# Cross-attention and FFN layer: gating weights one step later, linear weights loaded inside period 0, rows re-laid on the host

### What is the reference?

```python
# x (64, 128, 512), ctx (64, 128, 128): 16 heads of 32 in 4 groups that share keys and values
def xattn(q, k, v, Wc, bc):
    scores = einsum('bghsd,bgtd->bghst', qh, kh) / sqrt(32)
    out = einsum('bghst,bgtd->bghsd', softmax(scores), vh)
    return out.reshape(b, s, 512) @ Wc.T + bc

def ffn(x, w_gating, w_linear):        # w_gating (2, 512, 2048), w_linear (2048, 512)
    gate = gelu(qdot(x, w_gating[0]))  # qdot casts both sides to fp8 e4m3, result bf16
    return qdot(gate * qdot(x, w_gating[1]), w_linear)

x = x + xattn(layernorm(x), ctx, ctx, Wc, bc)
x = x + ffn(layernorm(x), w_gating, w_linear)
```

### What does the change do?

There are three parts. Gating block k is issued in step k + 3 instead of k + 2, and the last one (block 7) in slot 1 of period 0. The linear weights are no longer issued in the last two steps of the fill but in slots 3, 6, 9 and 12 of period 0, one quarter in each, behind `rstd_second`; each quarter has a semaphore of its own, and the first sequence's `down` waits for a quarter just ahead of its use. The host lays the linear weights and the context out so that each partition's row of a transfer is one contiguous piece of HBM.

```diff
             def load_ctx(q):
-                sp.dma_start(ctx_t[q % 2][:], ctx_in[q * R:(q + 1) * R].rearrange("k p d -> p k d")).then_inc(
+                sp.dma_start(ctx_t[q % 2][:], ctx_in[q]).then_inc(
                     ctx_ld[q % 2], 16)
...
             def load_linear(c):
-                pool.dma_start(wl8[:, 4 * c:4 * c + 4, :],
-                               w_linear[512 * c:512 * c + 512, :].rearrange("(m p) d -> p m d", p=P)).then_inc(wl_in, 16)
+                pool.dma_start(wl8[:, 4 * c:4 * c + 4, :], w_linear[:, 4 * c:4 * c + 4, :]).then_inc(wl_in[c], 16)
...
             for j in range(STEPS):
-                if filled(j - 2):
-                    load_gating(j - 2)
+                if j >= 3:
+                    load_gating(j - 3)
...
                 if j >= FILL:
                     rstd_first(j)
-                    load_linear(2 * (j - FILL))
-                    load_linear(2 * (j - FILL) + 1)
             for n in PERIODS:
                 a, b = (n + 2) * R, (n + 1) * R
                 for m in range(MC):
                     if quad(n + 1) and m == 1:
                         attn_low(b + 3)
+                    if n == 0 and m == 1:
+                        load_gating(WB - 1)
...
                     if quad(n + 1) and m in (3, 6, 9, 12):
                         rstd_second(b + m // 3 - 1)
+                        if n == 0:
+                            load_linear(m // 3 - 1)
...
-                    if s == 0:
-                        pe.wait_ge(wl_in, 16 * 4)
+                if s == 0:
+                    pe.wait_ge(wl_in[part], 16)
...
+        if name == "ctx_512":
+            a = np.ascontiguousarray(a.reshape(b // 4, 4, s, dk).transpose(0, 2, 1, 3))
+        if name == "L0_ffn_w_linear":
+            a = np.ascontiguousarray(a.reshape(-1, 128, a.shape[-1]).transpose(1, 0, 2))
```

More of the change, by code:

```diff
@@ L19, in build @@
     NB, S, D = x.shape
-    DK = ctx_in.shape[2]
+    DK = ctx_in.shape[3]
     HD = 32
@@ L26, in build @@
     SCALE = float(HD) ** -0.5
-    HID = w_linear.shape[0]
+    HID = w_linear.shape[1] * P
     KC = D // P
@@ L117, in build @@
         wg_in = [sem(f"wg_in{i}") for i in range(WB)]
-        wl_in = sem("wl_in")
+        wl_in = [sem(f"wl_in{i}") for i in range(4)]
         x_in = [[sem(f"x_in{i}_{k}") for k in range(R)] for i in range(XS)]
@@ L978 @@
         if name == "ctx_512":
-            a = np.ascontiguousarray(a.reshape(b, s, dk // 32, 32).transpose(0, 3, 2, 1))
+            a = np.ascontiguousarray(inputs[name].reshape(b, s, dk // 32, 32).transpose(0, 3, 2, 1))
             arrays[f"in_{name}_turned"] = a
```

### What did one profiled run look like?

How to read it: one execution, slowest core, us unless ns; L and a number is a source line. 1 busy time by engine, 2 the same in 40 slices (tenths; PEclk the granted TensorE clock), 3 DMA queues, 4 the chain that set the end, 5 groups by cost and what they waited for, 6 DMA issues and landing times.

```text
span 1222.9 us, 18610 instructions
## 1 busy us (share of the span) xinstructions
PE 1172.4 (96%) x5917; PEld 589.2 (48%) x5994; DVE 857.3 (70%) x1418; ACT 609.9 (50%) x1058; POOL 290.5 (24%) x405
## 2 busy tenths in 40 slices
PE   2779999999999999999999999999999999999998
PEld 1344545455454544545454454545545454454543
DVE  5777867677676777767677776777777677775532
ACT  1446455554636455554555545455464645545322
POOL 2245222122221223222122221212222222221100
PEclk9989999999999999999999999999999999999999
DMA  8979726355362533525354362535436263440000
GB/s 238 227 182 125 203 76 176 92 148 142 100 191 80 167 104 127 167 90 174 97 149 130 115 173 75 177 104 149 129 108 195 75 174 91 141 144 36 1 35 35
DMA packets 100161, 157.24 MB, mean 129 GB/s; under 512 B 15840, under 2 KB 27104, under 8 KB 99936
## 3 DMA queue, kind: packets, MB, share of 16 engines
q1 hardware_dynamic: 96800, 152.89, 42.8%
q0 software_dynamic: 3264, 3.15, 3.1%
HBM read 97.78 MB, written 50.33 MB: 121 GB/s over the span
## 4 chain that ended last, share of the span: by engine, by line
PE 90%; DMA 3%; SPq 3%; issue 1%; DVE 1%; ACT 1%; POOL 0%; ACTq 0%; DVEq 0%
PE bank L675 18%; PE bank L651 18%; PE bank L659 17%; PE bank L623 14%; PE bank L588 5%; PE bank L600 5%; PE bank L567 5%; PE bank L604 4%; PE bank L528 2%; DMA hi_scratch<-xT_hi 1%; PE bank L635 1%; DMA kraw<-in_ctx_turned 1%; SPq L206 1%; PE bank L575 1%; DMA lo_scratch<-xT_lo 1%
## 5 line engine op out<-in xcount | busy, mean ns | idle before, releaser
L445 ACT ACTIVATE gate<-bank 128x512 bf16<-128x512 f32 x256 | 151.9, 594 | 234.8 <-PE bank L651 233.4
L651 PE MATMUL bank<-xqT,wg 128*128 128x512 bf16 x990 | 257.1, 381 | 1.8
L659 PE MATMUL bank<-xqT,wg 128*128 128x512 bf16 x981 | 255.9, 379 | 1.5
L810 DVE TENSOR_REDUCE negmax<-bank 128x4 f32<-128x512 f32 x256 | 174.4, 690 | 115.0 <-PE bank L567 114.7
L675 PE MATMUL bank<-wl,act_raw 128*128 128x512 fp8e4 x1024 | 250.7, 381 | 0.0
L860 DVE TENSOR_TENSOR act_raw<-bank,gate 128x512 fp8e4<-128x512 f32 x256 | 174.6, 683 | 35.8 <-PE bank L659 28.6
L411 ACT ACTIVATE probs<-bank 128x512 f32<-128x512 f32 x256 | 139.9, 591 | 112.9 <-PE bank L588 112.2
L659 PEld LDWEIGHTS bank<-xqT,wg 128*128 128x128 fp8e4 x1024 | 99.0, 98 | 122.2 <-DVE act_raw L860 4.7
L322 POOL TENSOR_TENSOR attn_lo<-attn,attn_hi 128x512 fp32r<-128x512 f32 x64 | 81.8, 1278 | 303.3 <-ACT attn_hi L425 303.3
L675 PEld LDWEIGHTS bank<-wl,act_raw 128*128 128x128 fp8e4 x1024 | 86.5, 98 | 121.2 <-issue 38.1
L567 PE MATMUL bank<-kbd,xT_hi 128*128 128x512 f32 x256 | 131.9, 519 | 12.2 <-ACT xqT L438 5.8
(11 more groups left out here) (56 smaller groups left out, 1371.7 us busy)
## 6 DMA issues: line engine op xcount, KB each, us to landing
qT<-hi_scratch SPq DMA_DIRECT2D x128, 256.0 KB, 3.9
x_t<-in_x SPq DMA_DIRECT2D x64, 256.0 KB, 3.6
hi_scratch<-xT_hi SPq DMA_DIRECT2D x64, 256.0 KB, 2.0
lo_scratch<-xT_lo SPq DMA_DIRECT2D x64, 256.0 KB, 2.4
kbd<-kT SPq DMA_DIRECT2D x256, 64.0 KB, 3.0
qT<-lo_scratch SPq DMA_DIRECT2D x64, 256.0 KB, 3.4
out<-out_t SPq DMA_DIRECT2D x64, 256.0 KB, 2.0
kraw<-in_ctx_turned SPq DMA_DIRECT2D x192, 64.0 KB, 2.6
```

The costliest lines, as they stand in the source:

```text
L445: nc.scalar.activation(gate[t % 2][:], g_bank[t % 2][:], ACT.Gelu_apprx_tanh).then_inc(gelu_done, 1)
L651: mm = nc.tensor.matmul(g_bank[m % 2][:], wg8[:, m // 2, 0, c, m % 2 * P:(m % 2 + 1) * P], xqT[q % 2][:, c, :], start=(c == 0), stop=(c == ...
L659: mm = nc.tensor.matmul(f_bank[m % 2][:], wg8[:, m // 2, 1, c, m % 2 * P:(m % 2 + 1) * P], xqT[q % 2][:, c, :], start=(c == 0), stop=(c == ...
L810: nc.vector.tensor_reduce(negmax[s % 2][:].rearrange("p (j g) -> p g j", j=J)[:, g, :], b[:].rearrange("p (j t) -> p j t", j=J), AX.X, ALU ...
```

### What were the times without the change?

| | before |
|---|---|
| median of 3 runs | 1224.51 us (1224.13 to 1226.06) |
| profiled execution, its own time | 1224.66 us |
| span in the profile | 1222.9 us |
| TensorE (PE) busy | 1172.4 us, 96% |
| VectorE (DVE) busy | 857.3 us, 70% |
| ScalarE (ACT) busy | 609.9 us, 50% |
| GpSimd (POOL) busy | 290.5 us, 24% |
| hardware DMA queue | 152.89 MB, 42.8% of 16 engines |
| software DMA queue (the feed-forward weights) | 3.15 MB, 3.1% of 16 engines |

### What did the forecast say?

It took TensorE to bound nearly all the span, with transfers and SyncE's issues bounding the fill. Sum: 1224.5 - 2.4 (gating blocks) - 0.6 (context rows) - 0 (linear weights) = 1221.5 us, 8 times in 10 between 1218.4 and 1224.7.

### What happened to the run time?

The edit hardly moved the run time (+0.20%).

| | before | changed |
|---|---|---|
| median | 1225.63 us (1224.13 to 1228.16, 20 runs) | 1228.37 us (1225.20 to 1232.03, 20 runs) |
| ratio to before, 95% interval | | 1.0020 (1.0012 to 1.0027) |
| profiled execution, its own time | 1224.66 us | 1229.68 us |
| span in the profile | 1222.9 us | 1227.9 us |

The changed kernel is slower by 0.2%. The two profiled executions differ by 5.0 us of span, more than the medians do (2.7 us), so the trace shows a slower than middling execution of the changed kernel.

What follows compares the result with a forecast made beforehand.

Steps and rivals of the forecast that it cites:

- The linear weights leave 105 to 113 us, where TensorE is already fed, so I count 0.: End of the fill: moving the linear weights' loads out of 105 to 113 us was counted as 0 gain.
- A transfer moved inside that part earns nothing unless TensorE comes to wait for it.: From 110 to 1100 us, where TensorE is nearly always busy: moving a transfer there gains nothing unless TensorE waits.
- The strongest way to the other side: Period 0: fourth linear quarter lands at 158 to 161 us, TensorE waits 3 us, 1227.5 us; slower by over 0.2%: 0.07.
- The fill gains 2.4 us by the gating blocks' step: Fill to about 72 us: one gating load fewer frees at most 3.2 us of DMA, 2.4 us reaching the end.
- The re-laid rows gain 0.6 us: Fill: context in whole rows shortens two transfers by an estimated 0.3 us each, 0.6 us together.

### Why was the prediction wrong?

The main cause of the loss: the linear weights' bytes, now moved in period 0, share the DMA engines with the transfers that lead to the first attention scores of that period's rounds (the part behind its 16 slots of up products, where the down products stand), and TensorE comes to wait for the last of these, a small row of 8 KB with the maxima that the scores need. With the linear weights alone put back into the fill the kernel took 1223.73 us instead of 1228.37, 4.6 us less by the medians; by the ratios to the kernel before (0.9991 and 1.0020, taken beside their own runs of it) it is 0.0029 x 1225 = 3.6 us. Without the gating blocks' step the same move cost more: 1232.37 us against 1225.14 with the re-laid rows alone. The profile of the changed kernel shows 4.2 us: from the first up to the first down product 2.95 us more, and another 1.2 us to the last one, behind a fall of TensorE's clock. With the same four issues in period 0 but a quarter of the bytes, the kernel took 1224.17 us and TensorE did not wait there; so it is the bytes and not GpSimd's time (the packets, 144 for each load on average in both kernels, hardly explain it). By the ratios the prediction's terms become a gain of 1.1 us for the gating blocks and the rows, instead of 3.0, and a loss of 3.6 us for the linear weights, instead of nothing.

Point by point:

- **"The linear weights leave 105 to 113 us, where TensorE is already fed, so I count 0."** This step failed. It priced the place that the loads leave and not the one that they go to. There TensorE was busy for 39.83 of 40 us, which looks like room for transfers. But a busy engine can have a narrow margin: before the change the row of maxima landed at 152.8 us, and the scores that need it began at 154.12 us, when TensorE came free. That left 1.3 us. The changed kernel sent the row 2.4 us later, of which 0.8 us came from the fill, and it landed in 5.3 us instead of 2.6.
- **"A transfer moved inside that part earns nothing unless TensorE comes to wait for it."** The condition was right, and it came true. It was tested against the weights' own use only.
- **The strongest way to the other side: TensorE waits 3 us for the fourth linear quarter, 1227.5 us.** Place, size and time were near, the object was wrong, so that the time is near the measured one is in part luck. The prediction set the quarter's landing against the first down product (155.0 us); the products that need the fourth quarter started at 159.35 us in the kernel before, and in the changed one at 164.43 us, when the quarter had been there since 156.3 us (150.55 + 5.8). What came late was another transfer, of 8 KB, beside it. And shifting that quarter away does not cure it: sent with the third, in slot 9, the kernel still took 1227.32 us, with the row landing in 2.8 us but going out 4.2 us later (1.2 us of it from a longer fill in that trace), since SyncE's queue had waited for the queries' trip through scratch memory. The fourth quarter alone in period 0 brought 1.5 us of idle time, and 1.2 us by the medians (1224.93 against 1223.73), which is not clear of noise.
- **The fill gains 2.4 us by the gating blocks' step.** This term was too large: with that step and the re-laid rows alone the kernel took 1223.73 us, 1.4 us less than the re-laid rows alone (1225.14), and the ratio to before, 0.9991, has an interval that includes 1 (0.9981 to 1.0002), so that not even the direction is shown beyond noise. In the changed kernel the third of TensorE's small transposes of maxima in the fill came at 44.23 us instead of 46.12, a gain of 1.9 us, with one gating load fewer up to there. The next came at 57.44 us instead of 56.47, so the gain was lost. In between TensorE ran at about half of its clock for longer, as the windows show, first before and then changed (granted clock third from the end):

```profile
42.00:46.00 4.00, 1.17 (x8) 0.85 (x7) 3.97 (x8) 3.52 (x7) 0.00 (x0) 1.00 1.02 219
46.00:50.00 4.00, 3.61 (x15) 1.39 (x19) 3.30 (x8) 0.60 (x1) 2.94 (x4) 0.57 0.86 222
50.00:54.00 4.00, 4.00 (x25) 2.57 (x18) 1.87 (x4) 2.84 (x5) 1.39 (x2) 1.00 0.79 149
```

```profile
42.00:46.00 4.00, 1.24 (x5) 0.84 (x5) 3.13 (x7) 2.04 (x5) 0.83 (x3) 0.55 0.79 220
46.00:50.00 4.00, 3.30 (x14) 1.10 (x18) 2.80 (x4) 0.28 (x2) 3.01 (x3) 0.50 0.63 197
50.00:54.00 4.00, 4.00 (x17) 2.13 (x10) 0.54 (x1) 1.87 (x4) 0.00 (x0) 0.67 0.91 104
```

  Five traces of kernels with the gating blocks' step reach the first up product between 105.8 and 110.7 us, with almost the same fill; so one trace can't tell a microsecond there. Among these five the two latest are those that took longest between the two transposes (13.2 and 13.0 us, for 10.6 to 11.3) and had the lower clock from 50 to 54 us (0.67 and 0.78, for 0.95 to 1.00). Whether the clock makes that stretch long, or the waits in it lower the clock, and what makes the fill vary so, was not tried.
- **The re-laid rows gain 0.6 us.** The prediction named no row for it. Alone they gave 1225.14 us against 1225.01, no difference (ratio 1.0002, 0.9993 to 1.0011), although the DMA packets fell from 100161 to 92481 with them.

That a small transfer takes twice as long beside a big one on another queue is what the rows show: 5.3 to 6.7 us with a whole quarter sent 1.2 to 3.2 us ahead of it, 2.6 to 3.3 us in the runs without that. In the three traces with such a quarter the row landed 0.3 to 1.6 us after the quarter had. The Trainium skill, page "DMA: Bandwidth & Descriptors", section "Queues, rings and completion order", says that the engines serve the queues in turn by packets, and that a transfer's semaphore increment on an engine lands only after every earlier write from that engine, across its queues. The landings agree with that page; no run here tells its two mechanisms apart.

What stays open: why the linear weights moved without the gating blocks' step gave 1232.37 us, 4.0 us more than the changed kernel, which has both. Its trace has the same wait, 4.8 us long, with the row landing in 6.7 us and the linear quarter ahead of it in 8.8 us instead of 5.8; why that quarter was slower there was not tried.

### What carries over to other kernels?

A busy share near 100% doesn't say that transfers are free in a stretch: look up, for each transfer that feeds the bottleneck engine there, how long ahead of its use it lands, and compare that margin (here 1.3 us) with what a new load beside it adds (here 2.7 us to the landing of one small row, and 1.6 us to when it was sent, beyond the longer fill). When a load is moved, price the place it goes to by the transfers of others that run there, and not only by its own deadline. Here it was a small transfer at the end of a serial chain that came late, so look for such chains before a bulk load is put beside them.

### What was not expected of the hardware?

A single idle time of TensorE in its densest stretch can cost more than itself. After the 2.27 us in the changed kernel the granted clock showed 0.62 and then 0.53, towards the lower of its two levels (1.2 of 2.4 GHz), until it was back at 1.00 from 162 us on:

```profile
156.00:158.00 2.00, 0.00 (x0) 0.00 (x0) 0.69 (x2) 1.03 (x2) 0.00 (x0) 1.00 0.59 153
158.00:160.00 2.00, 1.89 (x5) 0.79 (x6) 0.00 (x0) 1.08 (x2) 0.00 (x0) 0.62 0.28 66
160.00:162.00 2.00, 2.00 (x7) 1.30 (x5) 0.90 (x2) 0.19 (x1) 0.00 (x0) 0.53 0.00 0
```

The stage from the first to the last down product was 1.2 us longer in that trace, and 1.9 us longer in the run whose idle time was 4.8 us. After the 1.52 us of idle time in the run with only the fourth quarter in period 0 the granted clock stayed at 1.00, and that stage was no longer than before (1063.4 us).
